# Moving DMA issues from SyncE to ScalarE and GpSimd, and a new order of the opening statistics

## The diff under test

SyncE's branches for the loads of gated rows (`H` items of `prep`), the later chunk's statistics tiles (`later load`) and its landing tiles (`land`) move to ScalarE; the stores of pairs (`keep`) move to GpSimd. The waits in front of each stay the same. In the opening, the second half's sums (`mean, 1`) come after the first half's root (`scale, 0`) instead of alternating with its squares; the first sums and differences of two weight units come ahead of the second half's root; four of the eight low parts of slot 6 go from GpSimd to VectorE. The load of `btu` stands one item earlier.

```diff
@@ extras @@
-            put(after, AT[c, 2 * hp, "P6"], "bt load", c, hp)
+            put(after, AT[c, 2 * hp, "P2"], "bt load", c, hp)
@@ plan @@
     for n in range(XD):
         add(("centre", 0, n))
+    add(("scale", 0))
+    for n in range(XD):
         add(("mean", 1, n))
-    add(("mean out", 1))
-    add(("scale", 0))
-    add(("prep", 0))
     for kt in range(8):
         add(("norm", 0, kt))
         add(("split", 0, kt))
+        if kt == 3:
+            add(("mean out", 1))
+    add(("prep", 0))
     for n in range(XD):
         add(("centre", 1, n))
...
+    for u in EU:
+        add(("first sums", u))
     add(("scale", 1))
...
         if kt == 3:
-            add(("combine", 4))
             add(("prep", 3))
             add(("post", 0))
         if kt == 5:
-            add(("combine", 5))
             add(("prep", 4))
@@ scalar_program (taken out of sync_program) @@
+            elif k == "later load":
+                n = a[0]
...
+                scalar.dma_start(T[n % 5], xin[row:row + 128, n % 4 * 512:n % 4 * 512 + 512]
+                               ).then_inc(st_in[n % 5].up("later", n, by=16), 16)
+            elif k == "land":
...
+                else:
+                    q.wait_ge(*[done["pair", s - 1, m] for m in (2, 3)
+                                for done in (act_x, pool_x)])
...
+                    scalar.dma_start(tiles(2 * tb, 1), src[kt]).then_inc(
+                        land_in[tb].up("land", s, by=16), 16)
...
             elif k == "prep":
                 i = a[0]
-                if i >= NP or ITEMS[i][2][0] == "H":
+                if i >= NP:
                     continue
                 c, u, name = ITEMS[i]
-                q.wait_ge(*weight_source(c, u, name))
                 if i >= NR:
                     q.wait_ge(used(i - NR))
+                if name[0] == "H":
+                    kb = int(name[1])
+                    q.wait_ge(*[hg_out[m % 2][c, m] for m in range(8) if GATED[m][1] == kb])
+                    scalar.dma_start(ring[i % NR][:], hgd[c, kb]).then_inc(
+                        hg_in[i % NR].up(i, by=16), 16)
+                    continue
+                q.wait_ge(*weight_source(c, u, name))
@@ vector_program @@
+            elif k == "split" and a[0] == 6 and a[1] % 2:
...
+            elif k == "first sums":
+                sum1(0, *a)
+                sum3(0, *a)
@@ pool_program (taken out of sync_program) @@
             elif k == "split":
                 j, kt = a
+                if j == 6 and kt % 2:
+                    continue
...
+            elif k == "keep":
+                s, m = a
+                hh, kt, slots = s // 8, s % 8, SPLITS[m][1]
+                q.wait_ge(act_x["pair", s, m], pool_x["pair", s, m])
+                for n, j in enumerate(slots):
+                    pool.dma_start(xd[j, :, kt, :, hh * 256:hh * 256 + 256],
+                                   PAIR[m % 2][:, n]).then_inc(
+                        pair_out[m % 2][n].up(s, m, by=16), 16)
```

More of the change, by code:

```diff
@@ L448, in split_of @@
             return (slot_in[j][kt // 4][j],)
-        return act_x["hi", j, kt], (dve_x if j in (2, 3) else pool_x)["lo", j, kt]
+        by_dve = j in (2, 3) or (j == 6 and kt % 2)
+        return act_x["hi", j, kt], (dve_x if by_dve else pool_x)["lo", j, kt]
     def centred(tb, n):
@@ L508, in prep @@
             c, u, name = ITEMS[i]
[L509 to L515, removed]
+            n, last = u + 1, u == UNITS - 1
+            if u < 0:
                 if name == "P5":
@@ L591, in sync_program @@
                 load(*a)
[L592 to L623, removed]
             elif k == "reload":
@@ L981, in scalar_program @@
                         act_x.up("spread", hh), 1)
+            elif k == "later load":
+                n = a[0]
+                if n >= 5:
+                    q.wait_ge(dve_s["later", n - 5])
+                elif n < 4:
+                    q.wait_ge(act_g["hi", 0, n], pool_g["lo", 0, n])
+                else:
+                    q.wait_ge(pe_made["X3", 7])
+                row = 1024 + n // 4 * 128
+                scalar.dma_start(T[n % 5], xin[row:row + 128, n % 4 * 512:n % 4 * 512 + 512]
+                               ).then_inc(st_in[n % 5].up("later", n, by=16), 16)
+            elif k == "land":
+                s = a[0]
+                hh, kt = s // 8, s % 8
+                if kt == 0:
+                    q.wait_ge(pe_spread[hh, 1])
+                else:
+                    q.wait_ge(*[done["pair", s - 1, m] for m in (2, 3)
+                                for done in (act_x, pool_x)])
+                for tb in range(2):
+                    col = 1024 + tb * 512 + hh * 256
+                    src = xT[:, col:col + 256].rearrange("(h k p) n -> k p h n", h=2, k=8)
+                    scalar.dma_start(tiles(2 * tb, 1), src[kt]).then_inc(
+                        land_in[tb].up("land", s, by=16), 16)
             elif k == "build":
@@ L1155, in post, with sum1, sum3 @@
                     finish(c, hp, 3)
+        def sum1(c, u):
+            r = ROLE[c, u]
+            q.wait_ge(wb_in[r["A21"]]["A21", c, u], wb_in[r["A22"]]["A22", c, u])
+            vector.tensor_tensor(wb[r["S1"]], wb[r["A21"]], wb[r["A22"]], ALU.add).then_inc(
+                dve_w.up("S1", c, u), 1)
+        def sum3(c, u):
+            r = ROLE[c, u]
+            q.wait_ge(dve_w["S1", c, u], wb_in[r["A11"]]["A11", c, u])
+            vector.tensor_tensor(wb[r["S3"]], wb[r["A11"]], wb[r["A21"]], ALU.subtract).then_inc(
+                dve_w.up("S3", c, u), 1)
         def combine(i):
@@ L1161, in combine @@
             r = ROLE[c, u]
[L1162 to L1171, removed]
+            a11, a12, s1, s2 = (wb[r[n]] for n in ("A11", "A12", "S1", "S2"))
+            if name == "P6":
                 if u > 0:
@@ L1175, in combine @@
                     q.wait_ge(*weight_of(AT[c, -1, "P3"]))
-                vector.tensor_tensor(s1, a21, a22, ALU.add).then_inc(
-                    dve_w.up("S1", c, u), 1)
-            if name == "P6":
+                if u >= 0:
+                    sum1(c, u)
+                elif c:
+                    sum1(c, u)
+                    sum3(c, u)
                 if u < 0:
-                    s3()
                     q.wait_ge(dve_w["S3", c, u], *weight_of(AT[c, u, "P1"]))
@@ L1256, in vector_program @@
                     dve_x.up("norm", tb, n), 1)
+            elif k == "split" and a[0] == 6 and a[1] % 2:
+                kt = a[1]
+                q.wait_ge(act_x["hi", 6, kt])
+                vector.tensor_tensor(xc(6, kt, True), source(1, kt + 8), xc(6, kt), ALU.subtract
+                                     ).then_inc(dve_x.up("lo", 6, kt), 1)
             elif k == "T1":
```

## What the kernel has to compute

```python
xn = (x - mean(x, -1)) / sqrt(var(x, -1) + 1e-5)
r, i = sigmoid(xn @ Wa.T + ba), sigmoid(xn @ Wx.T + bx)   # two 2048 x 2048 weights
a = exp(-8 * softplus(-Lam) * r)
u = sqrt(1 - a**2) * (i * xn)
h_t = a_t * h_(t-1) + u_t                                 # a scan over time
p = softmax(xn @ Wr.T + br)                               # 8 experts, the best one is taken
ffn = (((xn @ A[e].T) @ B[e].T) / 64) * max(p)            # e = argmax(p), rank 64
out = x + h + ffn
```

## The kernel as it stood

| what | value |
|---|---|
| median of 3 executions | 1726.98 us (1726.18 to 1735.01) |
| the profiled execution's own time | 1719.82 us |
| its span, slowest core (core 2) | 1717.9 us |
| busy PE / VectorE / ScalarE / GpSimd | 1608.4 / 972.9 / 699.8 / 790.9 us |
| 86 to 129 us: PE, VectorE, GpSimd busy | 34.48, 37.11, 42.61 of 43 us; clock 0.85 |
| 301 to 1000 us: PE busy | 647.11 of 699 us |
| 900 to 1000 us: PE busy, clock, DMA share | 85.33 of 100 us, 0.91, 0.88 |
| 1100 to 1500 us: PE busy | 399.53 of 400 us |
| `ring<-hgd` loads: number, median issue to landing | 64, 4.8 us |
| the load that the chain goes through at 921.90 us | 15.29 us |
| `xd<-pa` stores (`keep`) | 112, 128 KB each |

### Its profile

One profiled execution on the slowest core, in us unless ns is written; L12 is line 12 of the kernel. 1 busy time (PEld: TensorE's weight loads), 2 busy tenths in 40 slices (PEclk: granted clock), 3 DMA queues, 4 the chain that ended last, 5 costly groups with the idle time before them and its releaser, 6 DMA issues.

```text
span 1717.9 us, 22858 instructions; the slowest of 8 cores (1703.2 to 1717.9 us)
## 1 busy us (share of the span) xinstructions
PE 1608.4 (94%) x7328; PEld 732.2 (43%) x7360; DVE 972.9 (57%) x1023; ACT 699.8 (41%) x960; POOL 790.9 (46%) x418
## 2 busy tenths in 40 slices
PE   7788998989998988999896999999999999999997
PEld 3233553434443434444342445444444444444443
DVE  1485445765576756667563734474645556464655
ACT  2535243343535352544443223535353435344442
POOL 1496353434455644556462434353535343444431
PEclk9889999999999999999998999999999999999999
DMA  9102046644554452545559912423233333333331
GB/s 257 42 6 69 18 137 172 166 135 120 149 146 137 137 171 71 150 139 155 155 145 275 287 60 92 142 86 123 86 122 99 111 98 111 98 111 99 120 113 62
DMA packets 109588, 213.54 MB, mean 124 GB/s; under 512 B 10528, under 2 KB 51872, under 8 KB 107680
## 3 DMA queue, kind: packets, MB, share of 16 engines
q1 hardware_dynamic: 104112, 207.72, 40.2%
q10 hardware_dynamic: 5360, 4.37, 0.8%
HBM read 176.40 MB, written 35.65 MB: 123 GB/s over the span
## 4 chain that ended last, share of the span: by engine, by line
PE 67%; DVE 8%; issue 8%; DMA 7%; ACT 5%; POOL 3%; SPq 2%; ACTq 0%; DVEq 0%; POOLq 0%
PE pb L740 54%; PE pb L689 7%; DMA ring<-hgd 4%; PE pb L752 2%; PE pb L759 2%; POOL pa L1370 1%; ACT ring L1027 1%; POOL ring L1370 1%; ACT xs L816 1%; DVE wf L1176 1%; SPq L621 1%; DMA wf<-wu 1%; ACT pa L913 1%; DMA xd<-pa 1%; SPq L614 1%
## 5 line engine op out<-in xcount | busy, mean ns | idle before, releaser
L740 PE MATMUL pb<-xs,ring 128*128 128x512 f16 x6048 | 1329.1, 381 | 10.1 <-POOL ring L1370 8.5
L1370 POOL TENSOR_TENSOR ring<-wf,ring 128x1024 bf16<-128x1024 f32 x244 | 565.2, 2321 | 756.3 <-ACT ring L1027 740.1
L740 PEld LDWEIGHTS pb<-xs,ring 128*128 128x128 bf16 x6048 | 593.5, 98 | 729.3 <-issue 28.9
L1027 ACT ACTIVATE ring<-wf 128x1024 bf16<-128x1024 f32 x244 | 254.6, 1047 | 217.7 <-DVE wf L1187 74.7
L1057 DVE TENSOR_TENSOR ch<-ch,pb 128x512 f32<-128x512 f32 x96 | 65.8, 685 | 311.3 <-PE pb L740 224.9
L689 PE MATMUL pb<-ring,btb 128*128 128x512 bf16 x736 | 185.4, 406 | 50.3 <-DMA ring<-hgd 49.0
L846 ACT ACTIVATE ch<-pb 128x512 f32<-128x512 f32 x104 | 61.7, 593 | 271.8 <-PE pb L740 271.8
L689 PEld LDWEIGHTS pb<-ring,btb 128*128 128x128 bf16 x768 | 78.2, 103 | 151.7 <-issue 73.0
L1081 DVE TENSOR_TENSOR ch<-ch 128x512 f32<-128x512 f32 x64 | 70.2, 1097 | 49.4 <-ACT ch L873 43.7
L1370 POOL TENSOR_TENSOR pa<-pa 128x512 f16<-128x512 f32 x64 | 81.4, 1292 | 23.6 <-ACT pa L913 23.6
L1176 DVE TENSOR_TENSOR wf<-wf 128x1024 f32<-128x1024 f32 x34 | 67.1, 1973 | 41.6 <-POOL ring L1370 33.8
(11 more groups left out here) (114 smaller groups left out, 992.0 us busy)
## 6 DMA issues: line engine op xcount, KB each, us to landing
wf<-wu SPq DMA_DIRECT2D x142, 512.0 KB, 5.1
ring<-hgd SPq DMA_DIRECT2D x64, 512.0 KB, 4.8
out<-ch SPq DMA_DIRECT2D x64, 256.0 KB, 4.0
ch<-xT SPq DMA_DIRECT2D x62, 256.0 KB, 7.4
xd<-pa SPq DMA_DIRECT2D x112, 128.0 KB, 2.7
xs<-xd SPq DMA_DIRECT2D x14, 1024.0 KB, 17.5
pa<-xT SPq DMA_DIRECT2D x50, 256.0 KB, 6.6
aux<-btu SPq DMA_DIRECT2D x32, 256.0 KB, 5.3
```

The costliest lines, as they stand in the source:

```text
L740: mm = tensor.matmul(bank[b][:], w[:, ks(kt)], xc(j, kt, lo_x), start=(start and kt == 0 and n == 0), stop=(stop and kt == 7 and n == 2), ...
L1027: scalar.activation(hilo(i)[0], wb[ROLE[c, u][SOURCE[name]]], AF.Copy).then_inc(act_w.up("hi", i), 1)
L1370: pool.tensor_tensor(dst, src, hi, ALU.subtract).then_inc(mark.up(*key_of), 1)
```

## Timing with the edit

The edit saved 0.83% of the run time.

The changed kernel takes 1714.16 us (median of 6 executions), and the ratio of its time to that of the kernel before, in paired runs, is 0.9917 with a 95% interval of 0.9887 to 0.9946. It is faster by 0.8%, about 14 us.

What follows compares the result with a forecast made beforehand. TensorE was taken to bound the kernel, with only its idle time to win. Terms of 34 us (steady part), 11 us and 3 us (opening) summed to 48 us off 1727, giving 1679 us, range 1655 to 1708 us.

Steps and rivals of the forecast that it cites:

- The bound: Whole kernel: TensorE bounds it, busy for 1608.4 of 1717.9 us, and only its idle time can be won.
- The opening: Start of the kernel: the second half's sums fill TensorE's gap, about 11 us, and VectorE's shorter later chain gives 3 us.
- 11 us for the filled gap: Opening: TensorE stands until 68.77 us waiting for squares; the second half's sums fill that gap, about 11 us.
- 3 us for weight sums taken off VectorE's later chain: Opening: two sums and a difference of weights leave VectorE's later chain; GpSimd then limits, so 3 us more.
- I expect about 34 us of the 42.3 back: Earlier chunk, 301 to 1000 us: taking transfers off SyncE's queue wins about 34 of 42.3 us waited for gated rows.
- ScalarE issues the load three products ahead: Earlier chunk's steady part: ScalarE issues each load of gated rows about three products ahead, covering the 4.8 us to landing.
- 4.8 us to landing: Earlier chunk's steady part: time a load of gated rows takes to land, which the earlier issue should cover.
- The way in which it could end slower: ScalarE's weight halves come late, GpSimd's 112 store issues delay its own: 63 us, about 1742 us; chance of slower 0.07.
- The time to landing of the gated rows: Rival in the follow-ups, 301 to 1000 us: landing time sets TensorE's wait, staying near 33 us; no chance given.

## Review

### Why the prediction was right about the opening and wrong about the steady part

The forecast was 48 us off 1727: 34 us from moving the issues off SyncE and 14 us from the new order of the opening. The measured gain, about 14 us, comes from the opening: with the new order (and the `btu` load one item earlier) alone, and every transfer issued by SyncE as before, the ratio to the kernel before was 0.9917, the same as that of the whole change. Moving the issues was worth nothing that can be measured, because the later chunk's build, which runs among the first chunk's products on VectorE, ScalarE and GpSimd, holds TensorE up through whichever engine its late steps reach last. With the build left out TensorE's waits from 301 to 1100 us, on the mean of four cores as in all sums of waits below, fell from 52.6 to 15.2 us, and those for gated rows from 21.0 to 0.2 us.

- The bound was read rightly. TensorE bounds the kernel and its gaps were what could be won: with 37 us of its waits gone, in the run without the build, the four cores ended 55 us earlier. (The granted clock rose as the gaps went, on one core from 0.97 to 1.00 between 301 and 900 us.)
- The opening was sized rightly: 11 us for the filled gap and 3 us for weight sums taken off VectorE's later chain were forecast, together 14 (the measured interval is 9 to 20 us). The squares of the second half began 10.05 us earlier, at 58.72 instead of 68.77 us, and the first long run of matmuls 13.8 us earlier, at 137.31 instead of 151.13 us, on the slowest cores; on four cores compared each with itself it was 10.2 to 14.8 us. TensorE's waits up to 301 us fell by 11.0 us, from 42.3 to 31.3 us. How the gain divides into the 11 and the 3 us was not measured.
- The failed step is "I expect about 34 us of the 42.3 back". It took TensorE's wait of 42.3 us for the loads of gated rows as a cost of SyncE's queue alone, gone with the queue. In the changed kernel those waits were still 33.5 us on the slowest core, and 21.0 us where they had been 37.9 us on the mean of four. ScalarE issued a load at 450.29 us after waiting until 449.22 us for GpSimd's half of a pair and then issuing two landing tiles, and the rows were there 7.2 us too late. The forecast that ScalarE issues the load three products ahead left out that the landing's wait had moved into ScalarE's order, in front of the load. It also took 4.8 us to landing, the median of the whole kernel; from 301 to 900 us the median on the slowest core had been 7.2 us before the change, and the load just named took 11.11 us.
- Mending that was not enough, so the step fails more deeply. With the loads given back to SyncE, now free of the build's waits, TensorE's wait for them from 301 to 900 us fell from 16.6 to 3.2 us, and with the landing tiles given back instead, the wait from 301 to 1100 us fell from 21.0 to 6.8 us. All waits in that longer window still came to 52.4 and 52.6 us; before the change they were 53.0 us. VectorE's additions that free TensorE's PSUM banks (15.2 and 15.8 us, 1.9 us before the change) and GpSimd's weight halves (9.1 and 10.4 us, none before) took the place. The step treated a wait's name as its cause; what was late was the build.
- The way in which it could end slower, ScalarE and GpSimd held up by the moved issues, was there in part and small. With the pairs' stores given back to SyncE the waits were 46.8 instead of 52.6 us, and the ratio, 0.9923, could not be told from that of the whole change.
- The time to landing of the gated rows does not set the sum of the waits. With 14 of the build's 16 landings left out these loads landed in a median of 3.7 to 4.6 us instead of 6.4 to 7.1 us, but all waits from 301 to 900 us moved only from 41.6 to 39.6 us. How much of the wait for gated rows alone came from late issue and how much from slow landing was not told apart.

The Trainium skill, "DMA: Bandwidth & Descriptors", section "Issuing engines are not separate DMA queues", says that issuing from several engines saves only the issuing engine's own time, which is usually small beside the transfer. The time agrees: the moves brought no gain beyond the opening's 0.9917. But the reason here is another than the small cost of an issue, of which the sentence speaks: the moves also took waits out of SyncE's queue, and those for gated rows fell from 37.9 to 21.0 us, only for others to take their place.

### What to carry to other kernels

A wait that TensorE shows is the name of what came last, not always of what is late. Before a queue is relieved, look at what the relieved transfer would next stand behind, and sum all waits of the stretch, not those of one name. Moving an issue with its wait to an engine that works in order moves the wait, too: it then also holds that engine's arithmetic. And where background work is spread over several in-order engines, one run without that work tells what it costs altogether, before its parts are moved about.

### What the runs showed of the hardware

Issuing a store costs GpSimd time: each of the 112 issues kept it busy for 725 ns on average, 80.9 us in all. Such a store landed after a median of 4.6 us, where it took 3.3 us with the stores alone given back to SyncE. That the issuing engine is the cause is not shown: in the run that left out 14 landings GpSimd issued them as well, and they landed after 2.6 to 2.7 us on four cores.

One instruction of the build on VectorE became slower at the same time. This is a difference of two tiles, core 5, with the stores on GpSimd and then, in the run that gave only them back, on SyncE (busy us, mean ns):

```profile
L1215 DVE TENSOR_TENSOR pa<-pa 128x256 f32<-128x256 f32 x16 | 26.8, 1672 | 1.7
```

```profile
L1223 DVE TENSOR_TENSOR pa<-pa 128x256 f32<-128x256 f32 x16 | 12.7, 794 | 1.7
```

Its mean doubles, but not all of the build does: its five instructions on VectorE together take 106.8 against 98.5 us, and another difference (128x512) fell from 18.3 to 14.4 us. VectorE's busy time on that core from 301 to 1000 us is 455.6 against 440.2 us. The single executions show what happens. On core 6 of the changed kernel, once beside a subtraction of GpSimd (L1380, the low part of a weight) and once not:

```profile
441.53 3.25 DVE L1215 TENSOR_TENSOR pa<-pa 128x256 f32<-128x256 f32 x1
442.34 2.14 POOL L1380 TENSOR_TENSOR ring<-wf,ring 128x1024 bf16<-128x1024 f32 x1
```

```profile
705.04 2.16 POOL L1403 DMA_DIRECT2D xd<-pa  x3
705.48 0.42 DVE L1215 TENSOR_TENSOR pa<-pa 128x256 f32<-128x256 f32 x1
```

The first ends at 444.78 us, 0.30 us after GpSimd's subtraction. The second stands beside three issues of stores (L1403) and is not slowed. On core 5 all 16 are of one kind or the other: 8 overlap such a subtraction, take 2.38 to 3.25 us and end 0.28 to 0.29 us after it; 8 overlap none and take 0.42 or 0.43 us. With the stores back on SyncE 3 overlap and 13 do not. So it is not the issues that slow VectorE, but GpSimd's arithmetic, which the issues shift in time so that it meets this difference more often. The Trainium skill, "SBUF — State Buffer", section "Who interferes with whom", says that a VectorE instruction with two inputs in SBUF contends with a GpSimd instruction that reads SBUF. These instructions are of that kind, and the trace agrees. The 3.25 us above stand in the chain to the late load of gated rows at 450.29 us: ScalarE's half of the pair at 444.97 us waited for them.
